# V first, later row work: a reordering of the projection stage and of the row work in an attention and feed-forward layer

**Profile.** The page is one execution under the profiler, slowest core; times in us unless marked ns, Lnnn a source line. Parts: engine busy times, 40 slices in busy tenths (PEclk is TensorE's granted clock), DMA queues, the critical chain, the costliest instruction groups (busy, mean ns, idle before and its releaser), DMA issues.

```text
span 2857.0 us, 53643 instructions; the slowest of 8 cores (2832.4 to 2857.0 us)
## 1 busy us (share of the span) xinstructions
PE 2427.7 (85%) x18386; PEld 1216.9 (43%) x18386; DVE 1296.1 (45%) x1742; ACT 2126.4 (74%) x2093; POOL 325.2 (11%) x515
## 2 busy tenths in 40 slices
PE   1778888688888899899989998998999999998976
PEld 0333333233344444444444454444444444444432
DVE  3555555222235424643563357326623662366356
ACT  0000000199999999899989998999999999999941
POOL 2344433200001000000010001001000100010011
PEclk9999999899999999999999999999999999999988
DMA  7365522311133324432433253233324332433333
GB/s 147 80 139 115 120 87 69 106 64 64 64 126 119 117 103 145 145 108 94 152 138 108 96 188 138 101 120 141 138 93 145 123 130 94 155 116 138 134 140 103
DMA packets 114535, 336.01 MB, mean 118 GB/s; under 512 B 9328, under 2 KB 42096, under 8 KB 97392
## 3 DMA queue, kind: packets, MB, share of 16 engines
q1 hardware_dynamic: 73712, 259.02, 25.9%
q0 software_dynamic: 13824, 48.26, 6.7%
q10 hardware_dynamic: 26752, 25.31, 2.8%
HBM read 288.37 MB, written 67.24 MB: 124 GB/s over the span
## 4 chain that ended last, share of the span: by engine, by line
PE 44%; ACT 31%; issue 12%; DVE 5%; DVEq 3%; DMA 3%; POOL 1%; POOLq 0%; SPq 0%; ACTq 0%
ACT exp_sb L905 31%; PE ps_o L1022 14%; PE ps_sc L1103 8%; PE ps_pj L993 7%; PE ps_bg L1083 7%; PE ps_pj L998 4%; DMA x_sb<-x 2%; PE ps_bg L1080 1%; DVEq L531 1%; DVE xa_sb L543 1%; DVE st L530 1%; PE ps_t L940 1%; DVEq L687 1%; ACT rt_sb L896 1%; POOL rs L428 0%
## 5 line engine op out<-in xcount | busy, mean ns | idle before, releaser
L905 ACT ACTIVATE exp_sb<-ps_sc,bias_sb 128x1024 bf16<-128x1024 f32 x2048 | 2087.6, 1159 | 67.4 <-PE ps_sc L1103 53.1
L1022 PE MATMUL ps_o<-exp_sb,v_sb 64*65 64x512 bf16 x8192 | 1280.4, 379 | 5.6
L1103 PE MATMUL ps_sc<-q_sb,kT_sb 64*128 64x512 bf16 x4096 | 819.8, 381 | 191.0 <-ACT exp_sb L905 166.7
L1022 PEld LDWEIGHTS ps_o<-exp_sb,v_sb 64*65 64x65 bf16 x8192 | 545.2, 105 | 246.4 <-issue 168.5
L1103 PEld LDWEIGHTS ps_sc<-q_sb,kT_sb 64*128 64x128 bf16 x4096 | 254.9, 93 | 752.8 <-issue 713.6
L637 DVE COPY stage_sb<-ps_o 65x1024 f32<-65x1024 f32 x64 | 78.1, 1221 | 755.1 <-PE ps_o L1022 754.9
L905 ACT ACT_TABLE_LOAD x1 | 1.3, 1283 | 558.3 <-PE ps_sc L1103 558.3
L426 POOL TENSOR_SCALAR rs<-mv 128x1 f32<-128x1 f32 x128 | 32.4, 253 | 2113.6 <-DVE mv L532 2113.3
L452 POOL TENSOR_TENSOR sq_sb<-kq_sb 128x512 bf16<-128x512 bf16 x128 | 140.3, 1097 | 195.8 <-DVE kq_sb L593 195.4
L654 DVE STREAM_TRANSPOSE bc_sb<-turn_sb 32x1024 f32<-32x1024 f32 x128 | 157.1, 1227 | 4.4
L593 DVE TENSOR_SCALAR kq_sb<-ps_pj,bqk_sb 128x512 bf16<-128x512 f32 x128 | 96.0, 750 | 136.5 <-PE ps_pj L993 120.7
(11 more groups left out here) (143 smaller groups left out, 1588.1 us busy)
## 6 DMA issues: line engine op xcount, KB each, us to landing
v_sb<-v_h SPq DMA_DIRECT2D x64, 1040.0 KB, 9.6
kT_sb<-kt_h SPq DMA_DIRECT2D x64, 1024.0 KB, 7.3
x_sb<-x SPq DMA_DIRECT2D x63, 512.0 KB, 10.1
wr_sb<-wo_b SPq DMA_DIRECT2D x8, 2048.0 KB, 15.8
wr_sb<-wrt_b SPq DMA_DIRECT2D x8, 2048.0 KB, 17.0
x1c_sb<-x_h SPq DMA_DIRECT2D x32, 512.0 KB, 11.6
x_h<-x_sb POOLq DMA_DIRECT2D x31, 512.0 KB, 3.1
wr_sb<-wkt_b SPq DMA_DIRECT2D x7, 2048.0 KB, 15.4
```

What stands on the lines that cost most here:

```text
L905: e.activation(exp_sb[:, eo:eo + 1024], ps_sc[:, bp:bp + 1024], AF.Exp, bias=bias_sb[:, k // KT:k // KT + 1], scale=0.125).then_inc(s_exp, 1)
L1022: mm = e.matmul(ps_o[0:65, r2 * 512:(r2 + 1) * 512], v_sb[lo:lo + 64, vo:vo + 65], exp_sb[lo:lo + 64, eo:eo + 512], start=(kt == 0 and not ...
L1103: mm = e.matmul(ps_sc[:, bp + r2 * 512:bp + (r2 + 1) * 512], kT_sb[lo:lo + 64, sl * S + kt * 128:sl * S + (kt + 1) * 128], q_sb[lo:lo + 64 ...
```

**Old kernel.**

| | us |
|---|---|
| time, median of 3 runs | 2854.31 (2845.56 to 2886.89) |
| profiled execution, its own time | 2858.67 |
| its span (slowest core) | 2857.0 |
| TensorE busy | 2427.7 (85%) |
| ScalarE busy | 2126.4 (74%) |
| VectorE busy | 1296.1 (45%) |
| first exponential waits for its scores until | 558.3 |

**Computes.**

```python
h = LN(x) * gamma + beta
q, k, v = h @ Wq, h @ Wk, h @ Wv             # 16 heads of 64
w = softmax(q @ k.T / 8)                     # per head, 4096 x 4096
x1 = x + LN(concat_heads(w @ v) @ Wo)
y = LN(x1); prev = y shifted down by one row
xr = mu_r * y + (1 - mu_r) * prev
xk = mu_k * y + (1 - mu_k) * prev
out = x1 + LN(sigmoid(xr @ Wr.T) * (relu(xk @ Wk2.T) ** 2 @ Wv2.T))
```

**Modification.** In the first stage the order of the units is V, K, Q instead of K, Q, V, and so is the order of the weights. The row tiles of x are normalised one tile earlier than before (five ahead of the loop instead of four; statistics and normalising of tile t+1 where those of tile t stood), and the transposes of a tile come four units after its normalising, not one. The norm sums of Q run in the next chunk, those of the last chunk after its last unit. The loads for a pair wait only for that pair's own K and Q stores.

In the middle stage a block of row work takes 12 steps of a period of 15 (before: 11 of 14), all row work comes 12 steps later, the transposes come two steps apart, the mixes at listed steps, and the last 12 row steps run behind the last pair. The value halves have two steps with an extra half in each pair, picked where no row slots lie; the second half of a tile comes one step after its first, and the halves of one step share one order of row tiles.

```diff
--- before.py
+++ after.py
+        WEIGHTS = ("wv", "wk", "wq")
+        def norm_group(n, u):
+            at = {17: (n, 0), 21: (n, 1), 1: (n - 1, 2), 5: (n - 1, 3)}
+            return at[u] if u in at and at[u][0] >= 0 else None
...
         TAIL = ([("o", j) for j in range(4)] + [("v", 0), ("v", 1)] + [("t", j) for j in range(4)]
                 + [("v", 2), ("v", 3)] + [("r", j) for j in range(4)] + [("k", j) for j in range(4)])
-        FIRST = dict(zip(TAIL, (12, 26, 40, 54, 68, 82, 97, 100, 103, 106, 108, 122, 136, 150, 164, 178,
-                                192, 206, 220, 234)))
-        WIDTH = 11
-        def chunk_of(qc, kind):
-            return qc - 2 if kind == "v" else qc - 1
+        FIRST = dict(zip(TAIL, (0, 15, 30, 45, 60, 75, 97, 99, 101, 103, 106, 121, 136, 151, 166, 181,
+                                196, 211, 226, 241)))
+        MIXED = (105, 107, 109, 111, 113, 115, 128, 130)
+        WIDTH = 12
+        LATE = 12
+        def row_time(qc, k):
+            g = qc * NK + k - LATE
+            return (g // NK - 1, g % NK) if g >= NK else (None, 0)
+        def chunk_of(ch, kind):
+            return ch - 1 if kind == "v" else ch
...
                     return j
             return None
-        def first_half(j):
-            return j + (4 if j < 10 else 3 if j < 20 else 2)
-        halves_at = {n: [] for n in range(KT + 3)}
-        for j in range(KT):
-            halves_at[first_half(j)].append((j, False))
-            halves_at[first_half(j + 1) if j + 1 < KT else KT + 2].append((j, True))
-        for n in halves_at:
-            halves_at[n].sort()
+        def full(k):
+            return bool(slots_at((k - LATE) % NK))
+        def catch_up(pj):
+            at = [kt for kt in range(5, 30) if not full(pj * KT + kt) and not full(pj * KT + kt + 1)]
+            return at[0], next((kt for kt in at if kt >= at[0] + 8), at[0] + 1)
+        def halves_of(pj):
+            early, late = catch_up(pj)
+            found, j = {n: [] for n in range(KT + 3)}, 0
+            for n in range(4, KT + 2):
+                for _ in range(2 if n in (early, late) else 1):
+                    found[n].append((j, False))
+                    found[n + 1].append((j, True))
+                    j += 1
+            return {n: sorted(found[n], key=lambda half: not half[1]) for n in found}
+        halves_at = [halves_of(pj) for pj in range(NP)]
...
-            for o in range(NP):
-                e.wait_ge(d_kqs[o], 16 * 2 * QC)
             for s in range(2):
                 e.wait_ge(d_vs[s], 16 * (QC // 2))
+            e.wait_ge(d_kqs[0], 16 * 2 * QC)
             kv_load(0)
             for idx in range(NPAIR):
                 qc, pj = idx // NP, idx % NP
                 ch = qc - 1
+                if idx + 1 < NP:
+                    e.wait_ge(d_kqs[idx + 1], 16 * 2 * QC)
                 if idx + 1 < NPAIR:
                     kv_load(idx + 1)
...
                                         gam_sb[:, c:c + 1]).then_inc(s_fold, 1)
             x_stats(0)
-            for t in range(4):
-                if t + 1 < 4:
+            for t in range(5):
+                if t + 1 < 5:
                     x_stats(t + 1)
-                x_apply(t)
-                if t >= 1:
+                if t < 4:
+                    x_apply(t)
+                if 1 <= t:
                     take_tile(t - 1)
-            take_tile(3)
+            x_apply(4)
...
+                    if norm_group(n, u - 1):
+                        norm_max(*norm_group(n, u - 1))
                     if n + 1 < QC:
                         t = 4 * (n + 1) + u // 6
-                        if u % 6 == 1:
-                            x_stats(t)
-                        if u % 6 == 3:
-                            x_apply(t)
-                        if u % 6 == 5:
+                        if u % 6 == 1 and t + 1 < NT:
+                            x_stats(t + 1)
+                        if u % 6 == 4:
+                            if t + 1 < NT:
+                                x_apply(t + 1)
                             take_tile(t)
+            norm_max(QC - 1, 2)
+            norm_max(QC - 1, 3)
...
                     norm2(t0 + due("o", k, 12))
-                for c in range(CT):
-                    if k == FIRST["t", 3] + 3 + 3 * c:
-                        mix(c)
+                if k in MIXED:
+                    mix(MIXED.index(k))
                 if ch >= 1 and due("v", k, 2) is not None:
                     stats3(t1 + due("v", k, 2))
                 if ch >= 1 and due("v", k, 6) is not None:
                     idx, kt = qc * NP + k // KT - 1, k % KT
                     if idx >= 0 and kt == 2:
                         pair_out(idx)
-                    if qc >= 1:
-                        row_step(qc - 1, k)
+                    ch, row_k = row_time(qc, k)
+                    if ch is not None:
+                        row_step(ch, row_k)
                     if idx >= 0 and kt == 3:
                         pair_turn()
                     if idx >= 0 and kt == 5:
             pair_back(1)
             pair_norm(NPAIR - 1, 0)
             pair_norm(NPAIR - 1, 1)
+            for k in range(NK - LATE, NK):
+                row_step(QC - 2, k)
             a, b = 4 * (C - 1), 4 * C
             seam(C)
...
                     if u == 0:
                         e.wait_ge(s_trv, 4 * (n + 1))
-                    if n + 1 < QC and u % 6 == 4:
+                    if n + 1 < QC and u % 6 == 2:
                         give_tile(4 * (n + 1) + u // 6)
-                    if u in (9, 13, 17, 21):
-                        norm_mm(n, (u - 9) // 4)
+                    if norm_group(n, u):
+                        norm_mm(*norm_group(n, u))
                     if unit >= 4:
...
+            norm_mm(QC - 1, 2)
+            norm_mm(QC - 1, 3)
...
+            firsts = [0]
+            def av_half(step, opening, idx, kt, second):
                 n = idx * KT + kt
+                if opening and firsts[0]:
+                    e.wait_ge(s_av1, firsts[0])
                 if not second:
                     e.wait_ge(s_exp, exp_n(idx, kt))
                     if kt == 0 and idx >= 1:
                         e.wait_ge(s_oev, idx)
-                else:
-                    e.wait_ge(s_av1, n + 1)
-                straight = (n % 2 == 0) != second
+                    firsts[0] += 1
+                straight = step % 2 == 0
...
+            def row_slots(ch, k):
+                for kind, j, i in slots_at(k):
+                    if chunk_of(ch, kind) >= 0:
+                        row_slot(kind, chunk_of(ch, kind), j, i)
...
                     mm.then_inc(s_sct, 1)
-                    slots = slots_at(k) if qc >= 1 else []
-                    slots = [(kind, chunk_of(qc, kind), j, i) for kind, j, i in slots if chunk_of(qc, kind) >= 0]
-                    ready = [(idx - 1, j, second) for j, second in halves_at.get(kt + KT, []) if idx >= 1]
-                    ready += [(idx, j, second) for j, second in halves_at[kt]]
-                    for half in ready[:2]:
-                        av_half(*half)
-                    for slot in slots:
-                        row_slot(*slot)
-                    for half in ready[2:]:
-                        av_half(*half)
+                    pj = idx % NP
+                    ready = [(idx - 1, j, second) for j, second in halves_at[pj - 1].get(kt + KT, []) if idx >= 1]
+                    ready += [(idx, j, second) for j, second in halves_at[pj][kt]]
+                    for i, half in enumerate(ready):
+                        av_half(n, i == 0, *half)
+                    ch, row_k = row_time(qc, k)
+                    if ch is not None:
+                        row_slots(ch, row_k)
             for n in (KT, KT + 1, KT + 2):
-                for j, second in halves_at[n]:
-                    av_half(NPAIR - 1, j, second)
+                for i, (j, second) in enumerate(halves_at[NP - 1][n]):
+                    av_half((NPAIR - 1) * KT + n, i == 0, NPAIR - 1, j, second)
+            for k in range(NK - LATE, NK):
+                row_slots(QC - 2, k)
             def end_wait(n):
```

More of the change, by code:

```diff
@@ L82, in build_nc @@
         s_fold = sem("s_fold")
+        s_bvb = sem("s_bvb")
         s_vones = sem("s_vones")
@@ L230, in build_nc @@
                 + [("v", 2), ("v", 3)] + [("r", j) for j in range(4)] + [("k", j) for j in range(4)])
-        FIRST = dict(zip(TAIL, (12, 26, 40, 54, 68, 82, 97, 100, 103, 106, 108, 122, 136, 150, 164, 178,
-                                192, 206, 220, 234)))
-        WIDTH = 11
-        def chunk_of(qc, kind):
-            return qc - 2 if kind == "v" else qc - 1
+        FIRST = dict(zip(TAIL, (0, 15, 30, 45, 60, 75, 97, 99, 101, 103, 106, 121, 136, 151, 166, 181,
[8 more added lines that the diff above has]
+            return ch - 1 if kind == "v" else ch
         number = {}
-        for qc in range(1, QC):
+        for ch in range(QC - 1):
```

(78 more changed lines are left out.)

6 lines of the change are left out of this document (removed).

**Outcome.** Change in run time: -4.2%.

The changed kernel takes 2733.81 us (median of 4 runs, 2732.94 to 2734.54); the kernel before takes 2856.5 us in the same comparison. The ratio is 0.9583, 95% interval 0.9554 to 0.9611: 4.2% faster. Timed runs in which the cores of a die had a lower mean granted clock than usual and took longer are left out of all ratios here, and none of the profiled executions is one of them.

A forecast was written before the change was run, and what follows sets the result against it. TensorE should set the first stage's pace but stalls for row tiles; the exponentials set the middle stage's. Terms -72 - 8 - 9 - 30 + 5 + 8 = -106 us give 2748 us, range 2695 to 2800.

The forecast's parts named there:

- First stage, -80 us foreseen: First stage: normalising four units ahead of the transposes removes 72 us of TensorE waits, plus 8 us for matmuls no longer restarting.
- two waits of TensorE: First stage, seven chunks: transposes waiting 60.6 us for normalised rows, next chunk's products 11.5 us for the transposed copy; both go.
- matmuls that no longer restart after a stall: First stage: a further 8 us added to the gain from the removed waits.
- The smaller wait: First stage: the next chunk's products wait 11.5 us for the transposed copy; said to go.
- Between the stages, -9 us foreseen: After the last product: V store (6.26 us) and V load (10.81 us) leave, an 8 us norms-to-bias chain stays; 9 us back.
- a fifth tile normalised ahead of it: Start of the kernel: a fifth tile ahead of the first product costs 5 us by estimate.
- Middle stage, -30 us foreseen: Middle stage: exponentials set the pace; of ScalarE's 67.4 us idle before them, 30 us is taken back.
- The move that the prediction did weigh: Middle stage: TensorE held behind transposes and value blocks waiting for VectorE is some of the idle time; 30 us taken back.
- End stage, +8 us foreseen: Behind the last pair: most of the last k block's matmuls and its read-out come ahead of the end stage, costing 8 us.
- The other side: VectorE holds units back, half the first stage's 80 us comes, middle gains nothing: about 2810 us; within 2% given 0.15.

**Why the prediction was right, and where its sizes were off.**

The prediction was 2748 us, in a range of 2695 to 2800; 2733.8 us was measured. That the sum came so near is in part luck: the middle stage gave 50 us more than foreseen, the first stage 23 us less, and the start and the end stage cost 11 us more.

The main cause of the faster time is two removed stalls and one better schedule, not the new order or the longer periods. First, the row tiles of x are normalised one tile earlier: with that alone the kernel took 0.9739 of the time before, as much as with the whole new first stage (0.9749). Second, the load of a chunk's fourth x tile is issued one pair earlier (a line of the change that the diff ahead leaves out), and third, a step no longer carries four value halves with row work between them: with these two alone the kernel took 0.978 of the time, and the middle stage fell from 2172.4 to 2107.7 us. The product, 0.9739 x 0.978 = 0.952, leaves nothing of the measured 0.958 to the rest of the change. That the two parts add up is taken from the stages: the new first stage alone left the middle stage within 3 us of what it was. No run has the three edits together and nothing else.

**First stage, -80 us foreseen, -56.7 measured.** The prediction had two waits of TensorE go, 72 us in all, and added 8 us for matmuls that no longer restart after a stall. The mechanism was right: on the slowest core the transposes' waits for normalised rows went from 60.6 to 0.9 us. The smaller wait, 11.5 us for the transposed copy, was said to go and stayed at 11.1. The restarts were there too: before, the granted clock of the slowest core was at half for eleven stretches of its chunks, 41 us in all; after, for three, 13 us in all. But on four of the eight cores, the slowest of this run among them, TensorE was granted a clock of 0.81 for 160.8 us. One of these (core 5), from 129 us on (length, busy time and count of PE, PEld, DVE, ACT, POOL, granted clock, transfer share, GB/s):

```profile
129.00:289.00 160.00, 154.52 (x685) 64.64 (x683) 89.64 (x137) 0.00 (x0) 66.28 (x90) 0.81 0.65 133
289.00:437.00 148.00, 142.25 (x755) 64.48 (x753) 98.34 (x152) 0.00 (x0) 66.22 (x79) 1.00 0.36 103
```

Core 2, which kept the full clock in the same stretch:

```profile
129.00:289.00 160.00, 151.01 (x809) 68.45 (x807) 107.26 (x163) 0.00 (x0) 80.69 (x105) 1.00 0.68 149
```

In the same 160 us core 5 ran 685 matmuls and core 2 809, with TensorE busy about 97% and 94%. The first exponential came at 500 us on core 5 and at 474 us on core 2. But cores 3 and 7, which never had the 0.81 either, began at 492 us: there the transposes still waited 11 to 12 us for normalised rows, and the clock was at half for 27 to 33 us of the chunks. So the 0.81 put the slowest core 8 to 26 us behind the cores without it, and is not the only thing that can take the missing 23 us. In a run with the new first stage alone no core had a clock of 0.81, and one still began the exponentials at 500.9 us, with transposes waiting up to 8 us for rows whose power GpSimd made late. What delayed GpSimd there was not tested. With the row tiles ahead alone, in the old order, neither the 0.81 nor such waits came (1.4 us on its slowest core): the chunks took 389 to 402 us on the eight cores, on average 72 us less than before (460 to 471 us).

**Between the stages, -9 us foreseen, -12.0 measured.** Right: the V store (6.26 us) and V load (10.81 us), which stood one after the other behind the last product, left the path. But with V first the products of the bias for V now stand ahead of the first product:

```profile
64.69 3.59 PE ps_f L1003 x8
...
69.21 3.58 PE ps_f L1003 x8
...
76.99 5.07 PE ps_pj L1034 x16
```

The first product comes 9.1 us later (5 foreseen, for a fifth tile normalised ahead of it). The fifth tile costs some 3 us of that (first product at 70.7 instead of 67.5 us, means of the 8 cores, in the run with the row tiles ahead alone), and these two groups of 3.6 us make up most of the rest. The order V, K, Q is a draw: without it and with it the new first stage took 0.9739 and 0.9749 of the time.

**Middle stage, -30 us foreseen, -79.7 measured.** This is the mis-sized term. The prediction took part of the 67.4 us of ScalarE's idle time before the exponentials and put it down to transposes and value blocks (the blocks v of the row work) waiting for VectorE. The value blocks did wait, 25.6 us, but why VectorE was late was not asked. It waited for a load of x, 37.7 us in seven chunks, that SyncE issued right behind 2 MB of K and V; issuing the load one pair earlier, a line of the change for which the prediction has no term, took 27.7 us off the middle stage with no other edit. The other half could be read only in part from the idle time: in steps with four value halves TensorE took 1.41 us from score to score and was busy all the time, where the exponentials otherwise follow each other every 1.0 us. The new schedule of the halves alone took 33.0 us, about half of it from ScalarE's idle time (67.4 to 51.4 us) and half from the busy time of the exponentials (2087.6 to 2072.4 us). With the whole change the idle time fell by 57.0 us (67.4 to 10.4) and that busy time by 17.8 us (2087.6 to 2069.8). The move that the prediction did weigh, the transposes and mixes clear of the softmax pieces, is within the 11 us that the early load and the new halves together leave over (2107.7 against 2096.6 us).

**End stage, +8 us foreseen, +14.8 measured.** Right in kind: the prediction put the last k block's matmuls and read-out ahead of the end stage. The timeline of the kernel after, behind the last exponential (2597.2 us):

```profile
2598.14 3.10 PE L1121 MATMUL ps_bg<-xkT_sb,wr_sb 64*128 64x512 bf16 x24
...
2604.78 1.38 DVE L692 TENSOR_TENSOR at_sb<-stage_sb,bc_sb 64x512 bf16<-64x512 f32 x2
2606.19 1.22 DVE L771 TENSOR_SCALAR k_sb<-ps_bg 128x1024 bf16<-128x1024 f32 x1
...
2607.56 5.68 PE L1202 MATMUL ps_bg<-wr_sb,at_sb 128*128 128x512 bf16 x14 [6.32 <-DVE k_sb L771]
...
2622.84 1.02 ACT L948 ACTIVATE e_sb<-ps_bg 128x1024 f32<-128x1024 f32 x1 [25.66 <-PE ps_bg L1202]
```

The kernel before, behind its last exponential (2736.3 us):

```profile
2737.36 3.19 PE L1156 MATMUL ps_bg<-wr_sb,at_sb 128*128 128x512 bf16 x14
...
2750.15 1.02 ACT L913 ACTIVATE e_sb<-ps_bg 128x1024 f32<-128x1024 f32 x1 [13.82 <-PE ps_bg L1156]
```

The last k block's matmuls now come behind the last pair, its read-out waits behind that pair's softmax pieces on VectorE, and the end stage's first product waits 6.32 us for it. After the pause the first 14 matmuls took 5.68 us, at a granted clock of 0.54, where the same 14 had taken 3.19 us at 1.00; the prediction counted the matmuls and the read-out, but not the softmax pieces ahead of it, nor the lower clock. The first read-out of the end stage comes 25.7 us after the last exponential instead of 13.8, which is 11.9 of the 14.8 us; the other 3 us were not traced.

**The other side.** The prediction's case of about 2810 us named VectorE as the limit of a denser first stage and new meetings of row work and softmax pieces. Neither came: VectorE was busy 241 of the 414 us of the chunks, and 10.4 us of idle time are left before the exponentials.

**What to carry to other kernels.**

Follow a stall back past the engine that is named to what that engine itself waited for: a block that waits for a read-out can hang on a load that another engine issued, and moving its issue is one line. Idle rows show only part of what merely bunched work costs; where one engine should set an even pace, list the steps that exceed it and look at what they carry. When a change bundles many moves, run the smallest ones alone: here three edits hold the gain, and the two largest rewrites brought nothing: the order V, K, Q as two runs show, the longer periods as the difference between runs has it.

**What the runs showed of the hardware.**

TensorE's granted clock was 0.81, between its two levels of 1.2 and 2.4 GHz, in the first stage of the changed kernel, on two cores of each die (0, 1, 4 and 5) from about 130 to 290 us. The core with it ran 685 matmuls in 160 us, one at the full clock 809. Before it fell TensorE had been busy 43 to 44 of 52 us; it rose again to 1.00 while TensorE stayed as busy (142 of 148 us). The traces of the two kernels nearest to it (the new first stage alone, and the row tiles ahead alone) don't show it in their first stage. What brings it on was not tested.

The Trainium skill (TensorE: Matmul & The Clock Gate, section "Seeing it yourself") tells of a current limiter that holds the clock at 13/16, or 81.2%, for a whole die for as long as the load lasts. The ratio agrees with the 0.81 here; that the whole die shows it and that it holds do not in this execution, where it ended after 160.8 us and spared two cores of each die. Another run comes nearer to the page: with the new first stage alone, one execution of 3034 us had a mean granted clock of 0.81 to 0.82 on all eight cores.
